# Two adjacency rounds: a list of single blocks, and the first block of thirteen row blocks taken in row block 1

### What is the reference?

```python
def _L0_gnn_ref(x, adj, W, b):            # adj: 8192 x 8192 of 0 and 1, x: 8192 x 128, W: 128 x 128
    neigh1 = adj @ x
    x1 = swish(neigh1 @ W + b)
    neigh2 = adj @ x1                      # needs all of x1
    return swish(neigh2 @ W + b)

h = maximum(layernorm(x), 0.0)
return x + _L0_gnn_ref(h, adj, W, b)
```

### Which lines change?

All engines now run through one list of visits, a visit being one block (before, a group of two), and the code is unrolled. A visit is `first`, `pack` or `lone` (first round only; kept or packed), `both` (c < row: both rounds), `side` (block 0 of row blocks 2 to 14, loaded within row block 1 for both rounds), `again` (a block of row block 0 loaded once more, for the second round) or `count` (once more, counted only). The side visits' first sums are parked in the not yet used x1 space and their second sums in `acc`; `merge_sides` adds them in the row block's turn. Five groups of row block 0 are not packed, three of its blocks are made fp8 by ScalarE, and the low halves of h and x1 are made by VectorE, the latter in one instruction. There are two banks for first sums. The number of loads of the adjacency stays 272.

```diff
-F8_SLOTS = 4
+F8_SLOTS = 8
+SIDE_ROWS = tuple(range(2, RB - 1))
+FIRST_GROUPS = {0: (2, 3, 4, 5, 6)}
+AGAIN_AT = {9: [(0, 0, "count")], 10: [(0, 1, "count"), (0, 2, "count")],
+            11: [(0, 3, "count"), (0, 14, "count"), (0, 15, "count")],
+            12: [(0, 4, "again"), (0, 5, "again"), (0, 6, "again")],
+            13: [(0, 7, "again"), (0, 8, "again"), (0, 9, "again")],
+            14: [(0, 10, "again"), (0, 11, "again")], 15: [(0, 12, "again"), (0, 13, "again")]}
+MADE_BY_SCALAR = (9, 10, 11)
+EARLY_UNITS = [(2, 5, 0, 0), (2, 11, 0, 1), (2, 14, 1, 1),
...
+               (6, 11, 1, 5), (6, 14, 2, 5), (7, 3, 3, 5), (7, 6, 4, 5), (7, 9, 5, 5)]
+TAIL_ROWS = (2, 3, 4, 5, 6, 7, 1, 8, 14, 9, 0, 10, 11, 12, 13, 15)
+def kind_of(row, c):
+    if c < row:
+        return "both"
+    if c // 2 in FIRST_GROUPS.get(row, ()):
+        return "first"
+    return "lone" if row % 2 and c == row else "pack"
+def phase_visits(row):
+    if row == 0:
+        return [(0, c, kind_of(0, c)) for c in range(CH)]
+    runs = [[c for c in (2 * g, 2 * g + 1) if c >= row] for g in range(row // 2, GR)]
+    known = list(range(1 if row in SIDE_ROWS else 0, row))
+    if row == 1 and SIDE_ROWS:
+        order = [(1, c, kind_of(1, c)) for run in runs for c in run]
+        sides = [(n, 0, "side") for n in SIDE_ROWS]
+        mixed = order[:6]
+        for k in range(max(len(order) - 6, len(sides))):
+            mixed += sides[k:k + 1] + order[6 + k:7 + k]
+        return mixed + [(1, 0, "both")]
...
+            for i, v in enumerate(VISITS):
...
+                if i >= SLOTS:
+                    sp.wait_ge(vector_took, VECTOR_TOOK[i - SLOTS])
+                    if SCALAR_TOOK[i - SLOTS]:
+                        sp.wait_ge(scalar_took, SCALAR_TOOK[i - SLOTS])
+                sp.dma_start(ring[:, i % SLOTS, :], adj[v.row, v.c]).then_inc(chunk_loaded[i % SLOTS], 16)
...
+            def side_copies(i):
+                n, row = SIDES.index(i), VISITS[i].row
+                sc.wait_ge(side_first, n + 1)
+                nc.scalar.activation(parked(row), in_halves((bank_first[0] if n % 2 else bank_again[0])[:, :]),
+                                     ACT.Copy, scale=UNSCALE).then_inc(side_parked, 1)
+                sc.wait_ge(visit_used, USED[i])
+                nc.scalar.activation(acc[:, row, :], bank_unit[n % 2][:, :], ACT.Copy, scale=UNSCALE)\
+                  .then_inc(side_copied, 1)
...
-                nc.gpsimd.tensor_tensor(h_lo[:, s, :], x_stage[:, s, :], h_hi[:, s, :], ALU.subtract)\
+                nc.vector.tensor_tensor(h_lo[:, s, :], x_stage[:, s, :], h_hi[:, s, :], ALU.subtract)\
...
-                nc.gpsimd.tensor_scalar(act[:, :], act[:, :], PART_SCALE, None, ALU.mult)\
-                  .then_inc(x1_widened, 1)
-                po.wait_ge(x1_widened, done)
-                nc.gpsimd.tensor_tensor(tiles(x1_lo, done - 1), as_tiles(act[:, :]),
-                                        tiles(x1_hi, done - 1), ALU.subtract).then_inc(x1_ready, 1)
+                nc.vector.scalar_tensor_tensor(out=tiles(x1_lo, row), in0=as_tiles(act[:, :]), scalar=PART_SCALE,
+                                               in1=tiles(x1_hi, row), op0=ALU.mult, op1=ALU.subtract)\
+                  .then_inc(x1_ready, 1)
...
+            def merge_sides(row):
+                ve.wait_ge(visit_used, USED[LAST_OF[row]])
+                ve.wait_ge(side_parked, SIDE_ROWS.index(row) + 1)
+                ve.wait_ge(x1_ready, row)
+                nc.vector.scalar_tensor_tensor(out=in_halves(neigh[:, :]), in0=in_halves(bank_first[row % 2][:, :]),
+                                               scalar=UNSCALE, in1=parked(row), op0=ALU.mult, op1=ALU.add)\
+                  .then_inc(neigh_copied, 1)
+                ve.wait_ge(side_copied, SIDE_ROWS.index(row) + 1)
+                to = acc[:, row, :]
+                nc.vector.scalar_tensor_tensor(out=to, in0=bank_both[:, :], scalar=UNSCALE, in1=to,
+                                               op0=ALU.mult, op1=ALU.add).then_inc(both_taken, 1)
...
+            def side_rounds(i):
+                n, v = SIDES.index(i), VISITS[i]
+                if n == 1:
+                    pe.wait_ge(neigh_copied, 1)
+                if n >= 2:
+                    pe.wait_ge(side_parked, n - 1)
+                pe.wait_ge(vector_took, VECTOR_TOOK[i])
+                for parts, bank in ((h_parts, bank_first[0] if n % 2 else bank_again[0]), (x1_parts, bank_unit[n % 2])):
+                    if parts is x1_parts:
+                        pe.wait_ge(x1_ready, v.c + 1)
+                        if n >= 2:
+                            pe.wait_ge(side_copied, n - 1)
+                    for t in range(TPC):
+                        for part in range(2):
+                            last = nc.tensor.matmul(bank[:, :], parts[:, part, v.c * TPC + t, :],
+                                                    f8ring[:, F8_SLOT[i], t * NB:(t + 1) * NB],
+                                                    start=t == 0 and part == 0, stop=t == TPC - 1 and part == 1)
+                    last.then_inc(side_first if parts is h_parts else visit_used, 1)
```

More of the change, by code:

```diff
@@ L20 @@
+from collections import namedtuple
 from contextlib import ExitStack
@@ L80 @@
[L80 to L106, removed]
@@ L128 @@
[L128 to L144, removed]
+Visit = namedtuple("Visit", "phase at row c kind")
@@ new lines, with x1_places @@
+UNPACK_LEAD = 2
+VECTOR_LOW_BEFORE = {12: (3, 4, 5, 6), 15: (7,)}
+TAIL_ROWS = (2, 3, 4, 5, 6, 7, 1, 8, 14, 9, 0, 10, 11, 12, 13, 15)
+TAIL_FLAG = 6
+def x1_places(phase):
+    return {"neigh": 0, "z": 1, "bias": 3, "swish": 3, "low": 5} if phase == 1 else \
+        {"neigh": 1, "z": 2, "bias": 5, "swish": 5, "low": 8}
+def kind_of(row, c):
[4 more added lines that the diff above has]
+    return "lone" if row % 2 and c == row else "pack"
@@ new lines, in phase_visits @@
+def phase_visits(row):
[10 more added lines that the diff above has]
+        return mixed + [(1, 0, "both")]
+    more = AGAIN_AT.get(row, [])
+    placed = [((k + 0.5) / len(runs), 0, k, [(row, c, kind_of(row, c)) for c in run]) for k, run in enumerate(runs)]
+    placed += [((k + 1) / len(known), 1, k, [(row, c, "both")]) for k, c in enumerate(known)]
+    placed += [((k + 0.6) / len(more), 2, k, [v]) for k, v in enumerate(more)]
+    return [v for _, _, _, vs in sorted(placed) for v in vs]
@@ new lines, with running @@
+VISITS = [Visit(n, at, *v) for n in range(RB) for at, v in enumerate(phase_visits(n))]
+INDEX = {(v.row, v.c, v.kind): i for i, v in enumerate(VISITS)}
+def running(true):
+    total, out = 0, []
+    for t in true:
+        total += bool(t)
+        out.append(total)
+    return out
+BY_SCALAR = [v.row == 0 and v.kind == "first" and v.c in MADE_BY_SCALAR for v in VISITS]
+COUNTED = [v.row > 0 and v.kind != "first" or v.kind in ("again", "count") for v in VISITS]
+VECTOR_TOOK = running(v.kind != "count" and not a for v, a in zip(VISITS, BY_SCALAR))
@@ new lines @@
+SCALAR_TOOK = running(a or counted for a, counted in zip(BY_SCALAR, COUNTED))
+USED = running(v.kind != "count" for v in VISITS)
+F8_SLOT = [(u - 1) % F8_SLOTS for u in USED]
+OWN = ("first", "pack", "lone", "both")
+FIRST_OF = {n: min(i for i, v in enumerate(VISITS) if v.row == n and v.kind in OWN) for n in range(RB)}
+LAST_OF = {n: max(i for i, v in enumerate(VISITS) if v.row == n and v.kind in OWN) for n in range(RB)}
+BOTH_OF = {n: [i for i, v in enumerate(VISITS) if v.row == n and v.kind == "both"] for n in range(RB)}
@@ new lines, with packed_groups, is_lone @@
+AGAIN_OF = {n: [i for i, v in enumerate(VISITS) if v.row == n and v.kind == "again"] for n in FIRST_GROUPS}
+SIDES = [i for i, v in enumerate(VISITS) if v.kind == "side"]
+PHASE_END = {n: max(i for i, v in enumerate(VISITS) if v.phase == n) for n in range(RB)}
+def packed_groups(row):
+    return [g for g in range(row // 2, GR) if g not in FIRST_GROUPS.get(row, ())]
+def is_lone(row, g):
+    return row % 2 == 1 and g == row // 2
+PACKED_SLOT = {key: k for k, key in enumerate((n, g) for n in range(RB) for g in packed_groups(n))}
@@ new lines @@
+FULL_GROUP = {key: k for k, key in enumerate(key for key in PACKED_SLOT if not is_lone(*key))}
+COUNT_COLUMN = {i: k for k, i in enumerate(i for i, v in enumerate(VISITS)
+                                           if v.kind in ("lone", "both", "side", "again"))}
+TAKES = [i for i, v in enumerate(VISITS) if v.kind != "count" and not BY_SCALAR[i]]
+TAKE_AFTER = {i: j for i, j in zip(TAKES, TAKES[1:])}
+PACK_1_AT = {INDEX[n, 2 * g + 1, "pack"]: (n, g) for n, g in FULL_GROUP}
+PACK_2_AT = {TAKE_AFTER[i]: key for i, key in PACK_1_AT.items()}
@@ L147, in graph_block, with tail_groups @@
+UNIT_AT = {(phase, at): n for n, (phase, at, _, _) in enumerate(EARLY_UNITS)}
+EARLY = len(EARLY_UNITS)
+EARLY_PARTS = {(row, c) for _, _, row, c in EARLY_UNITS}
+def tail_groups(row):
+    left = [g for g in packed_groups(row) if (row, 2 * g + 1) not in EARLY_PARTS]
```

(245 more changed lines are left out.)

448 lines of the change are left out of this document (136 added, 312 removed), and 3 rows, old and new, of the table EARLY_UNITS.

### What did one profiled run look like?

One profiled execution on the slowest core, in us unless ns is written; L12 is line 12 of the kernel. 1 busy time (PEld: TensorE's weight loads), 2 busy tenths in 40 slices (PEclk: granted clock), 3 DMA queues, 4 the chain that ended last, 5 costly groups with the idle time before them and its releaser, 6 DMA issues.

```text
span 1006.6 us, 15073 instructions
## 1 busy us (share of the span) xinstructions
PE 932.3 (93%) x4354; PEld 432.5 (43%) x4354; DVE 722.8 (72%) x1234; ACT 634.3 (63%) x958; POOL 93.2 (9%) x44
## 2 busy tenths in 40 slices
PE   1577788999999999999999999999999999999997
PEld 0233234344444444444444444444444444455553
DVE  7998788887979797869595959758477473245443
ACT  5559889887888787758575859668487582000001
POOL 2411011010201011101020201010010010100000
PEclk9799999999999999999999999999999999999999
DMA  8899999999989898969696969959599495000101
GB/s 361 306 344 390 423 382 405 416 365 370 371 369 377 304 399 313 383 249 388 253 377 254 376 263 387 409 224 411 239 390 415 146 425 210 1 22 33 41 32 44
DMA packets 42535, 298.58 MB, mean 297 GB/s; under 512 B 4720, under 2 KB 4976, under 8 KB 7024
## 3 DMA queue, kind: packets, MB, share of 16 engines
q1 hardware_dynamic: 42480, 297.95, 74.8%
HBM read 293.73 MB, written 4.19 MB: 296 GB/s over the span
## 4 chain that ended last, share of the span: by engine, by line
PE 76%; DVE 8%; DMA 8%; issue 5%; ACT 3%; ACTq 0%; SPq 0%; DVEq 0%
PE bank_first L905 30%; PE bank_sum L898 24%; PE bank_sum L913 18%; DMA adj_ring<-adj_dram 7%; DVE f_ring L654 2%; PE bank_z L890 2%; DVE unpacked L611 1%; DVE f_ring L648 1%; DVE folded L674 1%; DVE folded_twice L658 1%; ACT acc L456 1%; ACT signs_even L456 1%; PE bank_first L890 1%; DMA acc<-x_dram 0%; DVE unpacked L700 0%
## 5 line engine op out<-in xcount | busy, mean ns | idle before, releaser
L905 PE MATMUL bank_first<-f_ring,h_parts 128*128 128x512 fp8e4 x2048 | 527.7, 385 | 66.8 <-issue 22.9
L905 PEld LDWEIGHTS bank_first<-f_ring,h_parts 128*128 128x128 f16 x2048 | 200.2, 99 | 321.6 <-issue 98.8
L648 DVE SCALAR_TENSOR_TENSOR f_ring<-adj_ring,columns 128x2048 fp8e4<-128x2048 f32 x112 | 256.0, 2290 | 30.7 <-issue 23.1
L913 PE MATMUL bank_sum<-f_ring,x_parts 128*128 128x512 fp8e4 x896 | 260.1, 382 | 0.0
L898 PE MATMUL bank_sum<-unpacked,x_parts 128*128 128x512 fp8e4 x1152 | 256.5, 379 | 0.0
L654 DVE TENSOR_SCALAR f_ring<-adj_ring 128x2048 fp8e4<-128x2048 f32 x144 | 184.1, 1292 | 38.0 <-DMA adj_ring<-adj_dram 33.4
L456 ACT ACTIVATE signs_even<-adj_ring 128x1024 uint8<-128x1024 uint32 x144 | 161.1, 1122 | 33.5 <-DMA adj_ring<-adj_dram 32.8
L898 PEld LDWEIGHTS bank_sum<-unpacked,x_parts 128*128 128x128 f16 x1152 | 112.7, 98 | 132.6
L456 ACT ACTIVATE acc<-adj_ring 128x1024 uint8<-128x1024 uint32 x144 | 161.5, 1124 | 11.7 <-DMA adj_ring<-adj_dram 7.9
L913 PEld LDWEIGHTS bank_sum<-f_ring,x_parts 128*128 128x128 f16 x896 | 88.3, 99 | 107.6 <-issue 3.4
L443 ACT ACTIVATE acc<-adj_ring 128x2048 uint8<-128x2048 uint32 x56 | 106.7, 1906 | 20.8 <-DMA adj_ring<-adj_dram 20.7
(11 more groups left out here) (54 smaller groups left out, 307.6 us busy)
## 6 DMA issues: line engine op xcount, KB each, us to landing
adj_ring<-adj_dram SPq DMA_DIRECT2D x272, 1024.0 KB, 7.2
acc<-x_dram SPq DMA_DIRECT2D x4, 1024.0 KB, 9.7
adj_ring<-x_dram SPq DMA_DIRECT2D x1, 4096.0 KB, 12.2
out_dram<-adj_ring SPq DMA_DIRECT2D x16, 256.0 KB, 2.0
w_sb<-w_dram SPq DMA_DIRECT2D x1, 64.0 KB, 18.5
b_sb<-b_dram SPq DMA_DIRECT2D x1, 64.0 KB, 20.0
```

Source lines behind the costliest of these rows:

```text
L648: nc.vector.scalar_tensor_tensor(out=to, in0=word, scalar=1.0, in1=code.broadcast_to([P, CHUNK]), op0=ALU.is_equal, op1=ALU.mult, saturate ...
L905: last = nc.tensor.matmul(bank_first[:, :], part[:, g * GT + t, :], f8_tile(p % F8_SLOTS, t), start=p == 0 and t == 0 and part is h_hi, st ...
L913: last = nc.tensor.matmul(bank_sum[0][:, :], part[:, g * GT + t, :], f8_tile(p % F8_SLOTS, t), start=g == 0 and t == 0 and part is x1_hi, ...
```

### How fast was the old version?

| | before |
|---|---|
| median of three runs | 1009.27 us |
| profiled execution, its span | 1008.34 us, 1006.6 us |
| granted clock, mean | 0.985 |
| TensorE busy | 932.3 us (93%), 4354 matmuls |
| VectorE busy | 722.8 us (72%) |
| ScalarE busy | 634.3 us (63%) |
| GpSimd busy | 93.2 us (9%) |
| loads of the adjacency | 272 of 1024 KB |
| chain that ended last | TensorE 76%, VectorE 8%, DMA 8%, issue 5%, ScalarE 3% |

### Faster or slower?

New time over old: 0.9864, so faster.

The changed kernel takes 993.34 us (median of four runs, 992.3 to 996.04); the kernel before, run beside it, 1008.91 us. The ratio is 0.9864, 95% interval 0.983 to 0.9897: 1.4% faster. The profiled execution took 992.3 us, its span is 990.4 us.

The account below looks back on a forecast made before the run. TensorE's matmuls were taken as an unmoved floor from 400 us to the tail, with gains in the first 300 us, where blocks arrive too slowly: 1009 - 11 - 10 + 4 + 8 - 12 = 988 us, between 968 and 1006.

Parts of the forecast that it names:

- Row block 0: 11 us were forecast: Row block 0: about 6 us less VectorE work and no GpSimd beside it, end near 61 us, some 11 us saved.
- nearly 10 us of waiting go: Row block 1: 29 loads of some 75 us now carry 73 us of matmuls, so nearly 10 us of waiting go.
- 4 us were put down for row blocks 2 to 5: Row blocks 2 to 5: loads and VectorE's work keep a deficit, so 4 us in all are given back.
- Row blocks 8 to 11: 8 us lost to loads and VectorE: Row blocks 8 to 11: loads and VectorE take 41 to 46 us against 38 to 43 of matmuls, 8 us lost.
- Shorter x1 chains and finer waits return 10 to 14 us: No place named: shorter x1 chains and finer waits return 10 to 14 us, entered in the sum as 12.
- The strongest way to the other side: Row blocks 1 to 11: VectorE bounds each and loses 3 us more in each, giving 1021 us; slower given 0.08.

### Why was the prediction right, and where its sum was off?

The forecast was 988 us between 968 and 1006, faster; measured were 993.34 us against 1008.91. The direction and the place were right; the terms were less so.

**Main cause.** The kernel is faster because TensorE gets to work earlier in the first 150 us: by then it had done 506 matmuls instead of 396. The largest part, by the medians, is the relief of VectorE in row block 0, by less work and by no GpSimd beside it. With the low halves of h back on GpSimd, three more groups of row block 0 packed and three blocks taken by VectorE, the kernel took 1002.18 us, 8.8 us more. The side blocks, the first blocks of later row blocks taken within row block 1, are the other part: without them it took 999.92 us, 6.6 us more. The ranges of these two runs overlap, so which part is larger is not shown. Against these stands a new wait: from 470 to 723 us TensorE stops six times at the turn of a row block, 9.6 us in all, since one bank holds the direct second sums and must be emptied first. With a second bank the kernel took 985.98 us, 7.4 us less.

**Row block 0: 11 us were forecast.** The copy of its sum, which ends it, came at 63.5 instead of 72.2 us, 8.7 us earlier, and undoing the most of it cost 8.8 us of the time. The step was right, and its size nearly. What it said only in passing, that no GpSimd works beside VectorE now, is worth nearly as much as the saved work: the low halves alone on GpSimd cost 5.2 us (998.5 us), the extra takes and folds alone 6.6 us (999.98 us).

**Row block 1: "nearly 10 us of waiting go".** The figures beside this term, 41 us of loads against 27 us of matmuls before and 75 against 73 after, make 12 us and not 10. In the trace TensorE's idle time within row block 1 fell from 12.7 to 5.1 us, and the row block took 81 us instead of 75. Against the kernel without side blocks, 75 to 150 us holds 55 matmuls more, 11.9 us. The return is larger than set: 4 us were put down for row blocks 2 to 5, and the stretch from 200 to 300 us alone gives back 24 matmuls, 5.2 us. The net was forecast at 6 us, and the kernel keeps 6.6 us. A block moved ahead with both its rounds leaves its row block with one double visit less, at a time when blocks are still scarce.

**Row blocks 8 to 11: 8 us lost to loads and VectorE.** This is the step whose cause was wrong. In these row blocks, 389 to 559 us, TensorE was idle 4.0 us: 3.2 us for the bank, and 0.8 us for blocks that VectorE was still turning into fp8. From 400 to 800 us, where it was never idle before, it was idle 12.7 us: 9.6 us are the waits for the bank, at the start of row blocks 10 to 15, 2.6 us the first unit of the tail, and 0.6 us VectorE. That about 8 us were lost behind the middle is luck: the second bank gives back 7.4 us. Loads and VectorE had their share only once the stops were gone: 2.0 us more of waiting for taken blocks. The prediction read the busy shares of loads and VectorE and not the one bank that the kernel keeps for all direct sums. A row block's last visit uses it, and from row block 10 on the first visit does too, so emptying the bank lies bare between them. Before, every row block began with a group that had only its first round.

**"Shorter x1 chains and finer waits return 10 to 14 us".** This term was taken from nothing that could be summed. The one part of it that was tried, the second bank for first sums, is worth 3.4 us by the medians (996.72 us without it), which scatter could make. If the parts add, which no run shows, those that were tried make 8.8 + 6.6 + 3.4 - 7.4 = 11.4 us of the 15.6; for the other 4 us (single blocks instead of groups, x1's low half in one instruction, the unrolled code) no run was made, and they stay open. There is one sign of them in the traces: up to 400 us TensorE waited 11.8 us for the copies of first sums before, and not at all after the change; with one bank put back only 2.3 us came back over the whole run. The second bank alone therefore does not explain it.

**The strongest way to the other side**, VectorE bounding each row block and 1021 us, did not come. VectorE was busy 94.26 of 100 us between 200 and 300 us, and TensorE did 448 matmuls there against 435 before.

### What carries over to other kernels?

Where work is moved ahead to fill an idle engine, count what its old place loses as well: here 11.9 us won became 6.6. Before a new order of work is taken, look at each accumulator bank at the turn: if the last use of one round and the first of the next both need it, the copy between them is bare time on the busiest engine. When the busiest engine is late at the start, look first at the engine that feeds it, and at what runs beside that one.

### What did the runs show of the hardware?

VectorE and GpSimd held each other up by whole instructions, as the run with the low halves of h on GpSimd shows. A fold of VectorE, 0.42 us by itself, took 2.35 us when it began within an instruction of GpSimd, and ended 0.29 us behind it. GpSimd's instruction of 2.12 us became 3.15 us when it began within a fold. The Trainium skill, page "SBUF — State Buffer", section "SBUF: two separate sides", says that the port pair the two engines share is locked for a whole instruction by whichever starts first, where VectorE's instruction has two inputs in SBUF and GpSimd's reads SBUF. These instructions are of that kind, and they agree.

TensorE's cost of a late start is not only idle time. From before to after the span fell by 16.2 us, the idle time from 74.3 to 65.6 us, and the same 4354 matmuls took 924.8 instead of 932.3 us of busy time, at a mean granted clock of 0.995 against 0.985. From 25 to 50 us the grant was 0.80 before, between its two levels of 1.2 and 2.4 GHz, in a stretch where TensorE had stopped for 4.45, 2.42 and 4.69 us; after it was 0.93. The timeline of the kernel before shows what that costs sixteen matmuls: 5.37 us while the grant was 0.68, and 3.61 us at 1.00.

```profile
27.09 5.37 PE L905 MATMUL bank_first<-f_ring,h_parts 128*128 128x512 fp8e4 x16 [4.45 <-issue]
34.89 3.61 PE L905 MATMUL bank_first<-f_ring,h_parts 128*128 128x512 fp8e4 x16 [2.42 <-issue]
```

So 7.5 of the 16.2 us lie in slower matmuls and in the starts after a stop: eight matmuls alone take 1.89 us, and 0.43 us a pair, 1.72 us for eight, in a row without a stop.
